# Another order of pieces, loads and splits around an indirect gather

**Profiler page.** One profiled execution on the slowest core, in us unless ns is written; L12 is line 12 of the kernel. 1 busy time (PEld: TensorE's weight loads), 2 busy tenths in 40 slices (PEclk: granted clock), 3 DMA queues, 4 the chain that ended last, 5 costly groups with the idle time before them and its releaser, 6 DMA issues.

```text
span 227.5 us, 2242 instructions; the slowest of 8 cores (220.2 to 227.5 us)
## 1 busy us (share of the span) xinstructions
PE 187.9 (83%) x755; PEld 137.5 (60%) x755; DVE 156.5 (69%) x145; ACT 91.9 (40%) x103; POOL 137.1 (60%) x73
## 2 busy tenths in 40 slices
PE   0936886995898630099999999999999999999976
PEld 0725675884755520054566687676776778878755
DVE  0204515799759850029987799999998989999720
ACT  4302546140216500020550917746745476485321
POOL 5754315999257334800393686976996898989000
PEclk9995967999589995559999999999999999999997
DMA  5661771020911492120000039300000000000000
GB/s 93 183 145 15 190 186 14 12 55 20 215 10 15 65 204 38 9 57 0 1 3 0 0 86 234 122 0 1 0 0 3 0 0 0 0 0 3 0 0 0
DMA packets 9606, 11.26 MB, mean 49 GB/s; under 512 B 6834, under 2 KB 7691, under 8 KB 9084
## 3 DMA queue, kind: packets, MB, share of 16 engines
q1 hardware_dynamic: 7610, 8.05, 15.3%
q10 hardware_dynamic: 706, 2.75, 4.5%
q0 software_dynamic: 1280, 0.33, 2.2%
HBM read 9.79 MB, written 0.29 MB: 44 GB/s over the span
## 4 chain that ended last, share of the span: by engine, by line
PE 51%; DMA 26%; POOL 15%; issue 4%; ACT 2%; DVE 0%; POOLq 0%; ACTq 0%
DMA gathered<-table,idx 25%; PE z L595 16%; PE z L615 8%; PE z L606 7%; PE z L607 7%; POOL gathered L497 6%; POOL w_lo L517 5%; POOL lo L505 4%; PE right L561 3%; PE z L626 3%; PE z L627 3%; PE z L636 3%; PE half_prod L665 2%; DMA ids_sb<-ids_bases 1%; PE z L648 1%
## 5 line engine op out<-in xcount | busy, mean ns | idle before, releaser
L505 POOL TENSOR_TENSOR lo<-prod,hi 128x1536 fp32r<-128x1536 f32 (+1 forms) x26 | 85.3, 3298 | 32.9 <-ACT hi L859 26.5
L736 DVE TENSOR_TENSOR prod<-x_spread,right 128x1536 f32<-128x1536 f32 (+1 forms) x48 | 74.3, 1572 | 11.7 <-PE z L595 9.9
L595 PE MATMUL z<-prod,w_sb 128*128 128x256 f32 (+3 forms) x192 | 74.8, 530 | 3.6 <-DVE prod L736 1.9
L859 ACT CAST hi<-prod 128x1536 fp32r<-128x1536 f32 (+1 forms) x30 | 41.2, 1377 | 58.7 <-DVE prod L736 58.5
L497 POOL DMA_INDIRECT gathered<-table,idx x40 | 39.4, 985 | 40.3 <-DMA gathered<-table,idx 33.5
L595 PEld LDWEIGHTS z<-prod,w_sb 128*128 128x128 f32 (+1 forms) x192 | 39.3, 209 | 23.1 <-issue 14.1
L615 PE MATMUL z<-lo,w_hi 128*128 128x512 f32 (+1 forms) x101 | 29.3, 411 | 14.2 <-POOL lo L505 14.1
L606 PE MATMUL z<-hi,w_lo 128*128 128x512 f32 (+1 forms) x101 | 36.5, 373 | 1.1 <-issue 0.6
L736 DVE TENSOR_TENSOR prod<-x_left,right 117x512 f32<-117x512 f32 (+1 forms) x29 | 18.7, 666 | 25.9 <-POOL lo L505 15.8
L607 PE MATMUL z<-hi,w_hi 128*128 128x512 f32 (+1 forms) x101 | 35.0, 358 | 0.0
L561 PE MATMUL right<-x_parts,select 104*117 104x512 f32 (+3 forms) x75 | 30.5, 468 | 4.0 <-DVE prod L736 3.8
(11 more groups left out here) (58 smaller groups left out, 136.3 us busy)
## 6 DMA issues: line engine op xcount, KB each, us to landing
x_spread<-x_dram SPq DMA_DIRECT2D x3, 1280.0 KB, 8.5
w_sb<-w1s ACTq DMA_DIRECT2D x2, 640.0 KB, 4.6
x_spread<-w2s ACTq DMA_DIRECT2D x1, 1280.0 KB, 9.7
wt_sb<-wt SPq DMA_DIRECT2D x2, 512.0 KB, 9.2
x_left<-x_rows SPq DMA_DIRECT2D x3, 234.0 KB
gathered<-table,idx POOLq DMA_INDIRECT x40, 2.9
x_rows<-gathered SPq DMA_DIRECT2D x40, 8.0 KB
x_spread<-x_dram SPq DMA_DIRECT2D x1, 640.0 KB, 12.1
```

The lines of the kernel that those rows point to most:

```text
L505: nc.gpsimd.tensor_tensor(lo[:, n % LOWS, 0:width], prod[:, FULL_NO[e] % RING, 0:width], hi[:, n % HIGHS, 0:width], ALU.subtract).then_inc ...
L595: mm = nc.tensor.matmul(bank(t, layer), w, prod[0:rows, FULL_NO[e] % RING, k * cols:(k + 1) * cols], **flags(step, k == 0, c == chunks[-1]))
L736: nc.vector.tensor_tensor(shaped(prod[0:rows, n % RING, 0:width], e), left, r, ALU.mult).then_inc(made, 1)
L859: nc.scalar.copy(hi[:, n % HIGHS, 0:width], prod[:, FULL_NO[e] % RING, 0:width]).then_inc(hi_made, 1)
```

**Starting point.**

- time, median of 3 (lowest, highest): 227.8 us (227.48, 230.01)
- the profiled execution's own time: 229.65 us
- its span, slowest core: 227.5 us
- spans of the 8 cores: 220.2, 222.4, 220.6, 222.7, 220.5, 222.6, 227.5, 220.3 us
- TensorE matmuls busy: 187.9 us (83%)
- VectorE busy: 156.5 us (69%)
- GpSimd busy: 137.1 us (60%)
- ScalarE busy: 91.9 us (40%)
- granted TensorE clock, slowest core: 0.910

**Reference program.**

```python
e = jnp.stack([tbl_0[ids[:, 0]], ..., tbl_38[ids[:, 38]]], axis=1)    # (1024, 39, 16) float32
x0 = xk = e
for idx, (W, b) in enumerate(((w0, b0), (w1, b1), (w2, b2))):         # 128 outputs each
    z = relu(einsum('bhd,bkd,hks->bsd', x0, xk, W) + b[None, :, None])
    if idx != 2:
        xk = z[:, :64, :]
        direct.append(z[:, 64:, :])
    else:
        direct.append(z)
z = concatenate(direct, axis=1).sum(-1)
h = relu(concatenate([z, dense_ctx], axis=1) @ W_top1 + b_top1)
h = relu(h @ W_top2 + b_top2)
y = h @ W_top3
```

**Modification.** The places of all pieces, their kinds and several lags are set anew. VectorE makes the third layer's low weights, at a place in the list of pieces, and GpSimd keeps the second layer's. The two halves of the second layer's weights are loaded behind fetches 4 and 7 (before: behind nothing of the gather, and behind fetch 5); the third layer's stay behind fetch 10, now by a constant of its own. `FETCHES_EACH` acts on nothing, as all fetches are issued first. The number of free fetches (10) and of those under way after them (2) is as before.

```diff
@@ -101,10 +101,10 @@
 STAGES = {
-    (0, 0): (-36.5, 1.25), (0, 1): (26.5, 1.25), (0, 2): (49, 0.25), (1, 0): (-16.5, 2.5),
-    (1, 1): (36.5, 1.75), (1, 2): (70, 0.5), (2, 0): (44.5, 0.25), (2, 1): (59.5, 1.25), (2, 2): (84, 0.5),
-    (3, 0): (58, 0.25), (3, 1): (76.5, 1.25), (3, 2): (124, 1), (4, 0): (67, 1), (4, 1): (95, 3.5),
-    (4, 2): (131, 2.25),
+    (0, 0): (-24.5, 0.75), (0, 1): (17.5, 0.5), (0, 2): (82, 0.25), (1, 0): (-7, 1.5), (1, 1): (49.5, 3),
+    (1, 2): (118, 1), (2, 0): (77.5, 0.25), (2, 1): (113.5, 1), (2, 2): (155.5, 2.5), (3, 0): (90, 0.75),
+    (3, 1): (148.5, 1.25), (3, 2): (188, 3.25), (4, 0): (126.5, 0.75), (4, 1): (162.5, 3.25),
+    (4, 2): (214.5, 4.75),
 }
@@ -126,8 +126,8 @@
 KINDS = {
-    (0, 1): "WWWW", (0, 2): "DVPV", (1, 1): "WDWD", (1, 2): "PVPP", (2, 1): "WWPPWVPW", (2, 2): "PPPVPVPW",
-    (3, 1): "PVPPWVWW", (3, 2): "PVPVPVPW", (4, 1): "PPWWPVPW", (4, 2): "PVPVPVDV",
+    (0, 1): "WVDW", (0, 2): "DDDD", (1, 1): "DWWW", (1, 2): "PPDD", (2, 1): "WPWPWWWP", (2, 2): "PPPPPVPV",
+    (3, 1): "WWPVWPWV", (3, 2): "PVPVPVPW", (4, 1): "WWPWPWPW", (4, 2): "PVPVPDDW",
 }
@@ -154,24 +154,24 @@
 LEAVE_LAG = {
-    (0, 0): 6, (0, 1): 3, (0, 2): 0, (1, 0): 2, (1, 1): 6, (1, 2): 4, (2, 0): 2, (2, 1): 3, (2, 2): 4,
-    (3, 0): 4, (3, 1): 3, (3, 2): 2, (4, 0): 4, (4, 1): 4, (4, 2): 0,
+    (0, 0): 0, (0, 1): 2, (0, 2): 2, (1, 0): 9, (1, 1): 4, (1, 2): 7, (2, 0): 2, (2, 1): 3, (2, 2): 3,
+    (3, 0): 5, (3, 1): 3, (3, 2): 4, (4, 0): 4, (4, 1): 4, (4, 2): 4,
 }
 X_LOW_LAG = {
-    (0, 0): 3, (0, 1): 4, (0, 2): 1, (1, 0): 0, (1, 1): 2, (1, 2): 7, (2, 0): 1, (2, 1): 5, (2, 2): 7,
-    (3, 0): 5, (3, 1): 4, (3, 2): 0, (4, 0): 2, (4, 1): 1, (4, 2): 18,
+    (0, 0): 13, (0, 1): 6, (0, 2): 1, (1, 0): 0, (1, 1): 5, (1, 2): 11, (2, 0): 0, (2, 1): 5, (2, 2): 9,
+    (3, 0): 3, (3, 1): 2, (3, 2): 11, (4, 0): 4, (4, 1): 1, (4, 2): 19,
 }
 TURN = {
-    (0, 0): 1, (0, 1): 1, (0, 2): 3, (1, 0): 1, (1, 1): 2, (1, 2): 8, (2, 0): 4, (2, 1): 3, (2, 2): 5,
-    (3, 0): 0, (3, 1): 2, (3, 2): 10, (4, 0): 8, (4, 1): 0, (4, 2): 7,
+    (0, 0): 1, (0, 1): 1, (0, 2): 0, (1, 0): 0, (1, 1): 4, (1, 2): 7, (2, 0): 5, (2, 1): 1, (2, 2): 24,
+    (3, 0): 1, (3, 1): 7, (3, 2): 4, (4, 0): 0, (4, 1): 1, (4, 2): 11,
 }
-SPLIT_AHEAD = {1: 1, 2: 3, 3: 1, 4: 5}
+SPLIT_AHEAD = {1: 1, 2: 0, 3: 1, 4: 3}
 AHEAD = {
-    (0, 0): 26, (0, 1): 1, (0, 2): 5, (1, 0): 3, (1, 1): 6, (1, 2): 17, (2, 0): 3, (2, 1): 4, (2, 2): 4,
-    (3, 0): 4, (3, 1): 6, (3, 2): 4, (4, 0): 3, (4, 1): 4, (4, 2): 3,
+    (0, 0): 28, (0, 1): 2, (0, 2): 6, (1, 0): 3, (1, 1): 1, (1, 2): 22, (2, 0): 3, (2, 1): 3, (2, 2): 5,
+    (3, 0): 3, (3, 1): 4, (3, 2): 7, (4, 0): 3, (4, 1): 5, (4, 2): 3,
 }
-LOW_LAG = 2
+LOW_LAG = 1
 SUM_LAG = 5
 FIRST_OF = {e[:2]: n for n, e in reversed(list(enumerate(ENTRIES)))}
@@ -246,16 +246,25 @@
-HIGH_WEIGHTS_AT = {1: FIRST_OF[0, 1] + 1, 2: FIRST_OF[1, 1]}
-LOW_WEIGHTS_AFTER = {1: 20, 2: 22}
+HIGH_WEIGHTS_LAG = {1: -2, 2: -3}
+HIGH_WEIGHTS_AT = {1: FIRST_OF[0, 1] + HIGH_WEIGHTS_LAG[1], 2: FIRST_OF[1, 1] + HIGH_WEIGHTS_LAG[2]}
+LOW_WEIGHTS_AFTER = {1: 16, 2: 24}
+
+BY_VECTOR = {1: 0, 2: 1}
+LOW_WEIGHTS_LAG = {1: 37, 2: 7}
+LOW_WEIGHTS_AT = {layer: HIGH_WEIGHTS_AT[layer] + LOW_WEIGHTS_LAG[layer] for layer in (1, 2)}
 SPLIT_TOP_AT = FIRST_OF[2, 1]
 FETCHES_FIRST = 40
-FETCHES_EACH = 3
+FETCHES_EACH = 2
 FREE_FETCHES = 10
 OUTSTANDING = 2
+
+W2_AFTER = 10
+
+W1_AFTER = (4, 7)
 assert FETCHES_FIRST + FETCHES_EACH * (len(BY_POOL) - 1) >= FIRST_FETCH[TILES]
@@ -334,7 +343,7 @@
         w1_landed = sem("w1_landed")
         w2_staged_landed = sem("w2_staged_landed")
         w2_landed = sem("w2_landed")
-        hi_weights = sem("hi_weights")
+        hi_weights = [None] + [sem(f"hi_weights{layer}") for layer in (1, 2)]
         lo_weights = [None] + [sem(f"lo_weights{layer}") for layer in (1, 2)]
         bias_landed = sem("bias_landed")
         selecting_landed = sem("selecting_landed")
@@ -512,8 +521,8 @@
                 for n in range(0 if POOL_NO[e] == 0 else done - FETCHES_EACH, min(done, FIRST_FETCH[TILES])):
                     fetch(n)
                     for layer in (1, 2):
-                        if n == LOW_WEIGHTS_AFTER[layer] - 1:
-                            pool.wait_ge(hi_weights, layer)
+                        if not BY_VECTOR[layer] and n == LOW_WEIGHTS_AFTER[layer] - 1:
+                            pool.wait_ge(hi_weights[layer], 1)
                             nc.gpsimd.tensor_tensor(w_lo[layer][:], (w1_sb[:], w2_staged)[layer - 1], w_hi[layer][:],
                                                     ALU.subtract).then_inc(lo_weights[layer], 1)
                 lo_part(e)
@@ -808,6 +817,11 @@
                 for t in range(TILES):
                     if n == SPLIT_AT[t]:
                         x0_lo(t)
+                for layer in (1, 2):
+                    if BY_VECTOR[layer] and n == LOW_WEIGHTS_AT[layer]:
+                        dve.wait_ge(hi_weights[layer], 1)
+                        nc.vector.tensor_tensor(w_lo[layer][:], (w1_sb[:], w2_staged)[layer - 1], w_hi[layer][:],
+                                                ALU.subtract).then_inc(lo_weights[layer], 1)
                 if kind(e) == "V":
                     if waiting is not None and kind(waiting) == "V":
                         lo_part(waiting)
@@ -911,7 +925,7 @@
                     act.wait_ge(w1_landed, 32)
                 else:
                     act.wait_ge(w2_staged_landed, 16)
-                nc.scalar.copy(w_hi[layer][:], (w1_sb[:], w2_staged)[layer - 1]).then_inc(hi_weights, 1)
+                nc.scalar.copy(w_hi[layer][:], (w1_sb[:], w2_staged)[layer - 1]).then_inc(hi_weights[layer], 1)
             def copy_left(t):
                 act.wait_ge(left_made, t + 1)
@@ -938,15 +952,17 @@
             nc.scalar.copy(select_groups[:], of_groups).then_inc(select_ready, 1)
             half = CHUNKS // 2
             act.wait_ge(w0_landed, 32)
+            if W1_AFTER[0] > 0:
+                act.wait_ge(fetched[W1_AFTER[0] - 1], 16)
             act.dma_start(w1_sb[:, 0:half], w1s[:, 0:half]).then_inc(w1_landed, 16)
-            act.wait_ge(fetched[fetches(0) - 1], 16)
+            act.wait_ge(fetched[W1_AFTER[1] - 1], 16)
             act.dma_start(w1_sb[:, half:CHUNKS], w1s[:, half:CHUNKS]).then_inc(w1_landed, 16)
             act.wait_ge(bias_landed, 16)
             act.wait_ge(parts_cleared, 1)
             x0_hi(0)
             copy_left(0)
             copy_groups()
-            act.wait_ge(fetched[FIRST_FETCH[2] - 1], 16)
+            act.wait_ge(fetched[W2_AFTER - 1], 16)
             act.dma_start(w2_staged, w2s).then_inc(w2_staged_landed, 16)
             act.dma_start(wt1d_sb[:], wt1d).then_inc(dense_landed, 16)
             act.dma_start(dense_sb[:], dense_t).then_inc(dense_landed, 16)
```

**Effect.** The kernel now needs 7.8% less time.

The kernel after takes 211.4 us (median of 4, 209.59 to 212.36), beside 228.4 us for the kernel before, measured in the same comparison (227.48 to 230.01). The ratio is 0.9224, 95% interval 0.9125 to 0.9324: 7.8% less time. The time is that of the slowest of 8 cores, so it also holds the spread between them. An execution in which the cores of one half of the chip ran at a lower clock than the others is left out of the ratios. The profiled execution has spans of 203.1 to 208.8 us, on average 205.8 us, where before they were 220.2 to 227.5 us, on average 222.1 us.

What follows compares the result with a forecast made beforehand. It took GpSimd's order, every subtraction behind all forty fetches, as the bound: 10 us of gap filled plus 3 us from fetches minus 1.5 us for whole pieces, 11.5 us, from 227.8 to about 216.5 us, range 210 to 224 us.

Steps and rivals of the forecast that it cites:

- The main cause: GpSimd's subtractions stand behind all forty fetches; TensorE, needing the first before tile 3's first layer, stands still for 14.1 us.
- The fill of the gap: Before the first GpSimd piece, tile 3's first layer and one whole piece fill 10 us of TensorE's 14.1 us wait.
- TensorE's busy time: Across TensorE's work, three added whole pieces were to cost about 1.5 us.
- an earlier gather: In the chain of fetches, removing GpSimd's 5.65 us of low weights was counted as 3 us gained.
- three more whole pieces: Pieces added to TensorE's work, claimed to cost it about 1.5 us.
- Low weights on VectorE: Third layer's low weights leave GpSimd's chain of fetches (5.65 us, counted as 3 us); VectorE takes about 3 us for them.
- The other side of the prediction: VectorE late, moved loads slowing fetches: the gap only moves, about 230 us; chance of over 1% slower 0.07.

**Why the prediction was right, and where its sum was off.**

The direction and the range were right: 216.5 us was forecast, with 210 to 224 us, and the kernel takes 211.4 us. The gain is 17.0 us where 11.5 us were summed.

**The main cause, as forecast.** The prediction said that TensorE stands still for the first low part that GpSimd makes, because GpSimd issues all forty fetches ahead of it, and that giving this piece to VectorE lets later layers fill the gap. It is shown from both sides. On the kernel before, that one piece (of tile 0's third layer) given to VectorE and nothing else took 218.8 us against 227.2 us. On the kernel after, the same piece given back to GpSimd and nothing else took 227.5 us, a ratio of 1.0001 to the kernel before, and TensorE waited 14.6 us at it again. The gather's end is hardly earlier (its last fetch is issued 2.5 us sooner, by the medians of the cores). TensorE was made to meet that end later in its order.

**The fill of the gap: larger than forecast.** The prediction counted 10 us of the 14.1 us as filled, with the first layer of tile 3 and one whole piece. In 80 to 100 us TensorE was busy 5.60 us before and 20.00 us after on the slowest cores, 8.5 and 20.0 us on average: the gap is filled wholly. The one piece alone fills it to 16.6 us on average and then meets the gather again, at the rows of the last tile. The new order has 46 entries instead of 41 ahead of that tile's first product. With the one piece given to VectorE, moving only the split of that tile's rows to a later place won nothing (220.7 us against 218.8 us).

**The term that was mis-sized most: TensorE's busy time.** The prediction took 13 us off TensorE's idle time, 10 us for the gap and 3 us for an earlier gather, and put 1.5 us on its busy time, for three more whole pieces. Idle time fell by 13.1 us on average and by 13.4 us on the slowest core, so these two terms together came out right, though how they divide is not shown. Busy time did not rise. It fell by 3.2 us on average and by 5.3 us on the slowest core (187.9 to 182.6 us), and that is most of the difference between 11.5 and 17.0 us.

Part of it is the clock, which the prediction left out of the sum. Before, the granted clock was 0.63 in 80 to 100 us, a mixture of its two levels of 1.2 and 2.4 GHz, in the stretch that holds TensorE's 14.1 us wait; after it was 0.98. On the slowest core before, it was 0.50 from 90 to 102 us, so the same pair of matmuls just behind the wait took nearly twice as long as one 2 us later (start us, us, what):

```profile
100.32 1.91 PE L595 MATMUL z<-prod,w_sb 117*128 117x512 f32 x2
...
102.32 1.02 PE L595 MATMUL z<-prod,w_sb 117*128 117x512 f32 x2
```

TensorE was busy 5.7 us of the time from 96 to 102 us, which makes about 2.8 us lost there (an estimate from these rows). The kernel after with the one piece given back to GpSimd has the same matmuls as the kernel after, and the wait again: its busy time is 183.6 us on average instead of 181.4 us, 2.3 us more. The remaining 1 us to the 184.6 us before is not taken apart, nor is the price of the three whole pieces.

**Low weights on VectorE: right in sign and path, too small, and one cost overlooked.** The prediction valued them, with the moved loads, at 3 us through a gather that ends earlier, because GpSimd's subtraction for them (5.65 us) stands among the fetches. The rows of tile 3 do come 2.7 us earlier after than before, on average (69.8 instead of 72.4 us). As a change to the old order, loads and low weights together brought 0.6% (226.8 us), since TensorE still waited for the one low part. In the new order the low weights alone, given back to GpSimd, took 217.3 us at best against 211.4 us, and up to 223.5 us where cores fell behind.

Two things are seen in the profiled execution of that run, and no run takes them apart. The first is the path that was forecast: on the five cores that did not fall behind, the rows of tile 3 came 4.5 us later than on the same cores after, and these cores took 4.5 us longer (209.9 instead of 205.4 us). The second was not in the prediction: GpSimd's subtraction holds a subtraction of VectorE that is begun beside it. The three cores that fell behind (214.3 to 221.4 us) are those on which a low part was held, 6.7 to 7.6 us; on two of them the rows of tile 3 came as early as 70.2 and 70.6 us, so their lateness is not the gather's. That a held low part makes a core late is argued from this agreement. A possible link is the queue that brings the rows: in the run with loads and low weights both given back, that queue stood 22.0 us on the late core until VectorE had made a product of tile 0's third layer, issued the spread of tile 3's rows only at 94.73 us, and had eight relays of tile 4's rows behind it; in the kernel after, the slowest core issued that spread at 76.57 us.

The hold itself is plain in the kernel before. On the slowest core GpSimd's subtraction ran from 49.60 to 55.25 us, and a low part that VectorE had begun beside it took 6.00 us instead of 1.23 us:

```profile
50.33 6.00 DVE L755 TENSOR_TENSOR lo<-prod,hi 128x1024 fp32r<-128x1024 f32 x1
...
58.58 1.23 DVE L755 TENSOR_TENSOR lo<-prod,hi 128x1024 fp32r<-128x1024 f32 x1 [0.52 <-ACT hi L859]
```

A product, with one operand in PSUM, is not held: three of them beside the other such subtraction, from 41.31 us, took 4.55 us together, and none of that core's 48 products of this kind took longer than 1.76 us. The Trainium skill, "SBUF — State Buffer", section "Who interferes with whom", says that a VectorE instruction with two SBUF inputs contends with a GpSimd instruction that reads SBUF, and one with at most one SBUF input, outside the two-port modes, does not; by that rule, these rows agree.

**The other side of the prediction** was that VectorE would be late with its added subtractions and the gap would only move, with about 230 us. VectorE stayed ahead: after, TensorE waits for it 4.9 us at the start on the slowest core, and from 25 us on at most 1.7 us at a time on any core. This was not for the idle time that the prediction gave VectorE (3.21 of 20 us busy, the stretch of the gap): it made the third layer's low weights at 52.4 us, in a stretch of 20 us in which it was busy 17.60 us. A moved gap did show, but in an experiment: with the piece given to VectorE and tile 4's split put later on the kernel before, TensorE lost 2.1 us in 100 to 120 us that it had not lost with the piece alone.

**What stays open.** The piece, the loads, the low weights and tile 4's place together, on the old order, took 217.0 us. About 5 us to 211.4 us belong to the rest of the new order, and which kinds or lags carry them was not tried apart.

**What to carry to other kernels.**

When an engine issues a long gather and also computes, look for the first result that another in-order engine needs from it: that result, and not the work as a whole, ties the two together. One such piece among 93 entries held 8 us here, and 16 us once the rest had been arranged around its absence. A part that brings next to nothing by itself (loads and low weights together, 0.6%) can be worth more once the larger wait is gone (the low weights alone, 6 us), so small parts are best tried again on the new order, by taking them out of it. And before work moves between VectorE and GpSimd, read the longest, not only the mean, of VectorE's instructions that run beside it.

**What the runs showed of the hardware.**

- A VectorE subtraction with both inputs in SBUF that begins inside a GpSimd subtraction ends only after it: 6.00 us instead of 1.23 us, and 6.68 us instead of 1.76 us. What follows GpSimd's end is nearly a whole instruction: 1.08 to 1.10 us for 1,024 columns (1.23 us alone), 1.60 to 1.63 us for 1,536 (1.76 us alone) and 0.55 to 0.62 us for the split of a tile's rows (0.69 us alone). It is the same beside GpSimd's low parts: one in the last stage took 1.82 us instead of 1.23 us on every core of the kernel after.
- Which instruction is held depends on the moment, and so differs from core to core: in the execution with the low weights given back, three cores had a low part held (6.7 to 7.6 us) and spans of 214.3 to 221.4 us, and five had the split of a tile's rows held (2.6 to 6.5 us) and spans of 206.8 to 211.4 us.
- VectorE does the 128x2560 subtraction in 2.82 us, GpSimd in 5.65 us.
- Straight behind TensorE's wait of 14.1 us the granted clock was 0.50, and two matmuls took 1.91 us that took 1.02 us when it was 0.97 (102 to 104 us).
